# Dealing a channel mixing out to four 32-column tiles, and fractional transforms in plain float32 products

## The edit

Four things. The mixing writes 384 of the 512 pixels of each part in its tile as before, and the last 128 pixels of all three parts in the fourth tile, at three places; ScalarE's squares and strip copy read them from there in pieces of their own. The transforms use the channel, T and G as plain float32 operands, one product where there were three; the splits on GpSimd and the low parts on VectorE are gone, and each of T and G is copied by ScalarE once. In the prologue, `transforms_out` is issued ahead of `transforms_in`, ScalarE copies T ahead of the planes, and VectorE does its piece of statistics after the transposed copy. The copy of G waits for the last output transform of the image before.

```diff
@@ -194,10 +194,8 @@
         cur_fft = sb("cur_fft", [N, G])
         cur_w0 = sb("cur_w0", [N, 3, 2, G])
         el = sb("el", [N, 2, N])
-        ghi = sb("ghi", [N, 3, N], F32R)
-        glo = sb("glo", [N, 3, N], F32R)
-        xhi, xlo = sb("xhi", [N, N], F32R), sb("xlo", [N, N], F32R)
-        thi, tlo = sb("thi", [N, 2, N], F32R), sb("tlo", [N, 2, N], F32R)
+        gmat = sb("gmat", [N, 3, N])
+        tsb = sb("tsb", [N, 2, N])
         prow = sb("prow", [2, 2, 3, N])
         pimg = sb("pimg", [N, 4, N])
...
@@ -681,13 +678,11 @@
             def transforms_in(m, c):
                 f = m * S + c
                 if c == 0:
-                    pe.wait_ge(gl_sb, done(m))
-                pe.wait_ge(xs_sb, done(f))
-                pe.wait_ge(tl_sb, before(f))
-                mm(ps_t[:, 0:2 * N], xhi[:, :], ghi[:, 1:3, :], start=True, stop=False)
-                mm(ps_t[:, 0:2 * N], xhi[:, :], glo[:, 1:3, :], start=False, stop=False)
-                mm(ps_t[:, 0:2 * N], xlo[:, :], ghi[:, 1:3, :], start=False, stop=True)\
-                    .then_inc(t_ps, 1)
+                    pe.wait_ge(g_sb, done(m))
+                pe.wait_ge(raw_in[pair_slot(c)], pair_use(m, c) * 32)
+                pe.wait_ge(t_sb, before(f))
+                mm(ps_t[:, 0:2 * N], raw[pair_slot(c)][:, 0, c % 2, :], gmat[:, 1:3, :],
+                   start=True, stop=True).then_inc(t_ps, 1)
 
             def transposes(m, c):
                 f, image = m * S + c, raw[pair_slot(c)][:, 1, c % 2, :]
@@ -702,15 +697,11 @@
                 f = m * S + c
                 if c == 0:
                     pe.wait_ge(row_sb, done(m))
-                pe.wait_ge(tl_sb, done(f))
+                pe.wait_ge(t_sb, done(f))
                 pe.wait_ge(y_sb, before(f))
                 for part in range(2):
-                    cut = slice(1 - part, 3 - part)
-                    mm(ps_y[:, 0:2 * N], thi[:, part, :], ghi[:, cut, :],
-                       start=(part == 0), stop=False)
-                    mm(ps_y[:, 0:2 * N], thi[:, part, :], glo[:, cut, :], start=False, stop=False)
-                    last = mm(ps_y[:, 0:2 * N], tlo[:, part, :], ghi[:, cut, :],
-                              start=False, stop=(part == 1))
+                    last = mm(ps_y[:, 0:2 * N], tsb[:, part, :], gmat[:, 1 - part:3 - part, :],
+                              start=(part == 0), stop=(part == 1))
                 last.then_inc(y_ps, 1)
 
             def conjugates_out(m, c):
@@ -738,16 +729,23 @@
 
             def mixes(n, s, g, k):
                 b, first, slot = n * S + s, is_strip(s, 0), slot_of(k)
-                px = slice(k % 2 * PX, (k % 2 + 1) * PX)
                 pe.wait_ge(mix_in[slot], uses(n, g) * 16)
                 pe.wait_ge(planes_in[slot], uses(n, g) * 48)
                 pe.wait_ge(sq_sb, before(b))
                 pe.wait_ge(fft_sb, before(b))
-                mm(ps_mix[2 * G:3 * G, :], cur_fft[:, :], mixin[slot][:, 1, px],
+                three = slice(k % 2 * PX, k % 2 * PX + 3 * N)
+                fourth = slice(k % 2 * PX + 3 * N, (k % 2 + 1) * PX)
+                mm(ps_mix[2 * G:3 * G, 0:3 * N], cur_fft[:, :], mixin[slot][:, 1, three],
                    start=True, stop=not first)
                 for part in range(2):
-                    last = mm(ps_mix[part * G:(part + 1) * G, :], cur_freq[0:C + NP, part * G:(part + 1) * G],
-                              mixin[slot][0:C + NP, 0, px], start=True, stop=True)
+                    mm(ps_mix[part * G:(part + 1) * G, 0:3 * N], cur_freq[0:C + NP, part * G:(part + 1) * G],
+                       mixin[slot][0:C + NP, 0, three], start=True, stop=True)
+                mm(ps_mix[3 * G:4 * G, 2 * N:3 * N], cur_fft[:, :], mixin[slot][:, 1, fourth],
+                   start=True, stop=True)
+                for part in range(2):
+                    last = mm(ps_mix[3 * G:4 * G, part * N:(part + 1) * N],
+                              cur_freq[0:C + NP, part * G:(part + 1) * G],
+                              mixin[slot][0:C + NP, 0, fourth], start=True, stop=True)
                 if first:
                     last = mm(ps_mix[2 * G:3 * G, 0:N], b1rows[:, :], row0[:, :],
                               start=False, stop=True)
@@ -785,7 +783,7 @@
                     last.then_inc(c2_ps, 1)
 
             def make_g(m):
-                pe.wait_ge(tl_sb, done(m * S - 1))
+                pe.wait_ge(t_sb, done(m * S - 1))
                 pe.wait_ge(el_sb, done(m))
                 mm(ps_t[:, 0:2 * N], ET, el[:, :, :], start=True, stop=True).then_inc(g_ps, 1)
 
...
@@ -886,9 +884,11 @@
                         conjugates_out(*tout)
                         transposes(*tin)
                     else:
+                        if tout is not None and not back:
+                            transforms_out(*tout)
                         if tin is not None:
                             transforms_in(*tin)
-                        if tout is not None:
+                        if tout is not None and back:
                             transforms_out(*tout)
                         if tin is not None:
                             transposes(*tin)
@@ -941,9 +941,10 @@
 
             def copy_g(m):
                 act.wait_ge(g_ps, done(m))
-                act.activation(ghi[:, 1:3, :], ps_t[:, 0:2 * N], ACT.Copy)
-                act.activation(ghi[:, 0, :], ps_t[:, N:2 * N], ACT.Copy, scale=-1.0)\
-                   .then_inc(gh_sb, 1)
+                act.wait_ge(y_ps, done(m * S - 1))
+                act.activation(gmat[:, 1:3, :], ps_t[:, 0:2 * N], ACT.Copy)
+                act.activation(gmat[:, 0, :], ps_t[:, N:2 * N], ACT.Copy, scale=-1.0)\
+                   .then_inc(g_sb, 1)
 
             def raise_half(n, g, turn, i):
                 if i < 2:
...
@@ -996,18 +997,23 @@
                     act.wait_ge(mix_ps, done(b))
                     act.wait_ge(sum_sb, before(b))
                     act.wait_ge(abs_sb, before(b))
-                    act.activation(sq[G:2 * G, 0, :], ps_mix[0:G, :], ACT.Square)
-                    act.activation(sq[G:2 * G, 1, :], ps_mix[G:2 * G, :], ACT.Square)\
-                       .then_inc(sq_sb, 1)
-
-                def high_t(f):
+                    for part in range(2):
+                        act.activation(sq[G:2 * G, part, 0:3 * N], ps_mix[part * G:(part + 1) * G, 0:3 * N],
+                                       ACT.Square)
+                    act.activation(sq[G:2 * G, :, 3 * N:4 * N],
+                                   ps_mix[3 * G:4 * G, 0:2 * N].rearrange("p (a b) -> p a b", a=2),
+                                   ACT.Square).then_inc(sq_sb, 1)
+
+                def keep_t(f):
                     act.wait_ge(t_ps, done(f))
                     act.wait_ge(y_ps, before(f))
-                    act.activation(thi[:, :, :], ps_t[:, 0:2 * N], ACT.Copy).then_inc(th_sb, 1)
+                    act.activation(tsb[:, :, :], ps_t[:, 0:2 * N], ACT.Copy).then_inc(t_sb, 1)
 
                 def fft_strip(b, k):
                     act.wait_ge(win_sb, window_free(b))
-                    act.activation(dr[2 * G:3 * G, k * ROWS:(k + 1) * ROWS, :], strip(ps_mix[2 * G:3 * G, :]),
+                    act.activation(dr[2 * G:3 * G, k * ROWS:k * ROWS + 3, :], strip(ps_mix[2 * G:3 * G, 0:3 * N]),
+                                   ACT.Identity, bias=cur_bf[2 * G:3 * G, 0:1])
+                    act.activation(dr[2 * G:3 * G, k * ROWS + 3, :], ps_mix[3 * G:4 * G, 2 * N:3 * N],
                                    ACT.Identity, bias=cur_bf[2 * G:3 * G, 0:1]).then_inc(fft_sb, 1)
 
                 def magnitudes(b, k):
@@ -1057,18 +1063,21 @@
                         squares(b)
                         fft_strip(b, k)
                     if s < S - 1:
+                        early = not back and tin is not None and s < S - 2
+                        if early:
+                            keep_t(tin[0] * S + tin[1])
                         if tout is not None:
                             planes_out(*tout)
                         if s == S - 2 and ahead:
                             copy_g(q)
-                        if tin is not None and s < S - 2:
-                            high_t(tin[0] * S + tin[1])
+                        if tin is not None and s < S - 2 and not early:
+                            keep_t(tin[0] * S + tin[1])
                         if back:
                             magnitudes(b, k)
                             normalise(n, s + 1, (s + 1) // GROUP, (s + 1) % GROUP)
                         halves_at_end(s)
                         if tin is not None and s == S - 2:
-                            high_t(tin[0] * S + tin[1])
+                            keep_t(tin[0] * S + tin[1])
                     else:
                         if back:
                             magnitudes(b, k)
...
@@ -1106,18 +1115,6 @@
             pool.memset(dr[:, :, :], 0.0).then_inc(border, 1)
```

(64 more changed lines are left out.)

## The computation

```python
Fre = _frft2d(x_05, _frft_mat(H, alpha), _frft_mat(W, alpha))      # fractional Fourier transform, 2-D
Mix = jnp.concatenate([Fre.real, Fre.imag], axis=1)
Mix = _group_conv(Mix, conv05_w[None] * Y[..., None, None], conv05_b, 0)      # 1x1: 64 channels to 64
Fre_out = jax.lax.complex(Mix[:, :C1], Mix[:, C1:])
IFRFT = jnp.abs(_frft2d(Fre_out, _frft_mat(H, -alpha), _frft_mat(W, -alpha))) / (H * W)
...
fre = jnp.fft.rfft2(x_1)
mix = jnp.concatenate([fre.real, fre.imag], axis=1)
mix = _group_conv(mix, conv1_w[None] * Y1[..., None, None], conv1_b, 0)       # 1x1: 64 channels to 64
x_1 = jnp.fft.irfft2(jax.lax.complex(mix[:, :C0], mix[:, C0:]), s=(H, W))
...
out = jnp.concatenate([x_0, IFRFT, x_1], axis=1)
out = jax.lax.conv_general_dilated(out, conv2_w, (1, 1), [(1, 1), (1, 1)], ...) + conv2_b[None, :, None, None]
```

## The kernel as it stood

| quantity | before |
|---|---|
| time, median of 3 (lowest to highest) | 3938.69 us (3928.72 to 3941.45) |
| the profiled execution: time / span | 3942.29 us / 3940.5 us |
| busy share: TensorE / VectorE / ScalarE / GpSimd | 92% / 89% / 71% / 47% |
| mean granted TensorE clock | 0.974 |
| mixing products (L746, L749) | x1024 and x2048 instructions, 608 ns each |
| strip copy of the mixing bank (L1010) / squares (L999, L1000) | 679 ns / 589 and 590 ns |
| ScalarE copy with bias of 128 columns (L1034) | 359 ns |
| split of a channel on GpSimd (L1116, cast) | 345 ns |
| low part of T on VectorE, from 60 to 190 us (L1513) | 423 ns |
| last-convolution products (L766), busy | 1680.9 us |
| TensorE idle before L766, ended by VectorE | 42.7 us |

### One profiled run, no edit

How to read it: one execution, slowest core, us unless ns; L and a number is a source line. 1 busy time by engine, 2 the same in 40 slices (tenths; PEclk the granted TensorE clock), 3 DMA queues, 4 the chain that set the end, 5 groups by cost and what they waited for, 6 DMA issues and landing times. The chain is left out here.

```text
span 3940.5 us, 153302 instructions
## 1 busy us (share of the span) xinstructions
PE 3632.6 (92%) x52140; PEld 2392.3 (61%) x52140; DVE 3496.3 (89%) x8793; ACT 2801.6 (71%) x5882; POOL 1832.4 (47%) x1928
## 2 busy tenths in 40 slices
PE   3679999999999999999999999999999999999887
PEld 2556665666666566665666666566665666666544
DVE  4479998999989999998999989899998999989876
ACT  1377777777767777776777777677776777777774
POOL 1134454554535455454544545455453544545444
PEclk9999999999999999999999999999999999999999
DMA  4578786987869698796978879698786978867764
GB/s 138 170 215 236 208 258 187 262 222 231 244 189 261 181 262 240 209 256 176 267 212 239 243 200 263 179 264 225 227 252 178 264 201 245 241 188 222 198 168 121
DMA packets 798054, 860.76 MB, mean 218 GB/s; under 512 B 63590, under 2 KB 661300, under 8 KB 797172
## 3 DMA queue, kind: packets, MB, share of 16 engines
q1 hardware_dynamic: 797172, 849.82, 76.5%
HBM read 576.81 MB, written 272.76 MB: 216 GB/s over the span
## 5 line engine op out<-in xcount | busy, mean ns | idle before, releaser
L766 PE MATMUL bank<-tb,u 96*32 96x256 f32 x27648 | 1680.9, 388 | 42.9 <-DVE arena L1462 42.7
L1183 POOL TENSOR_TENSOR arena<-arena 32x512 f32<-32x512 f32 x512 | 669.9, 1308 | 1485.3 <-ACT arena L1000 1379.1
L766 PEld LDWEIGHTS bank<-tb,u 96*32 96x32 f32 x27648 | 859.9, 111 | 690.4 <-issue 127.8
L1034 ACT ACTIVATE dr<-bank,b0c 32x128 f32<-32x128 f32 x1024 | 367.9, 359 | 519.5 <-PE bank L735 507.5
L749 PE MATMUL bank<-arena,cur_freq 101*32 101x512 f32 x2048 | 544.4, 608 | 0.0
L746 PE MATMUL bank<-arena,cur_fft 128*32 128x512 f32 x1024 | 538.5, 608 | 0.0
L735 PE MATMUL bank<-arena,cur_w 128*32 128x128 f32 x12288 | 449.4, 280 | 92.3 <-ACT arena L991 42.5
L1142 POOL TENSOR_TENSOR arena<-arena 128x1024 f32<-128x1024 f32 (+1 forms) x193 | 475.3, 2463 | 66.8 <-issue 59.9
L735 PEld LDWEIGHTS bank<-arena,cur_w 128*32 128x32 f32 x12288 | 358.3, 112 | 211.8 <-ACT arena L991 88.9
L1537 DVE TENSOR_SCALAR dr<-bank,b0c 32x128 f32<-32x128 f32 x1024 | 358.3, 350 | 29.7 <-PE bank L735 6.0
L1490 DVE TENSOR_TENSOR arena<-dr 96x384 f32<-96x384 f32 (+1 forms) x513 | 384.7, 750 | 0.0
(11 more groups left out here) (168 smaller groups left out, 7659.8 us busy)
## 6 DMA issues: line engine op xcount, KB each, us to landing
planes<-arena SPq DMA_DIRECT2D x512, 320.0 KB, 4.3
stat_raw<-in_x SPq DMA_DIRECT2D x192, 512.0 KB, 5.0
arena<-planes SPq DMA_DIRECT2D x256, 384.0 KB
arena<-in_x SPq DMA_DIRECT2D x704, 128.0 KB, 4.2
arena<-in_x SPq DMA_DIRECT2D x176, 384.0 KB, 4.6
out<-arena SPq DMA_DIRECT2D x176, 384.0 KB, 3.9
arena<-in_x SPq DMA_DIRECT2D x256, 256.0 KB, 4.0
arena<-planes SPq DMA_DIRECT2D x256, 256.0 KB
```

The lines of the kernel that those rows point to most:

```text
L766: last = mm(bank[j * G:(j + 1) * G, w * 2 * N:(w + 1) * 2 * N], u2[:, m, dw, third * G:(third + 1) * G], tb[:, g % 2, m, 2 * quarter:2 * q ...
L1034: op = act.activation(dr[0:G, k * ROWS + r, :], ps_c0[p, 0:N], ACT.Identity, bias=b0c[0:G, 0:1])
L1183: pool.tensor_tensor(sq[G:2 * G, 0, :], sq[G:2 * G, 0, :], sq[G:2 * G, 1, :], ALU.add).then_inc(sum_sb, 1)
```

## Expected

TensorE was taken to bound the body, ScalarE close behind with 0.27 us of slack. Terms 35 + 40 + 20 - 30 gave 65 us faster, taken as 60: 3879 us, range 3825 to 3950 us.

## Measured

The edit saved 1.5% of the run time.

The changed kernel takes 3881.7 us (median of 4 runs, 3869.51 to 3883.16), the kernel before 3939.7 us (3928.72 to 3941.45): a ratio of 0.9848, 95% interval 0.9825 to 0.9871. The profiled executions had spans of 3940.5 us before and 3867.7 us after, 72.8 us apart. That is 15 us more than the 58.0 us between the medians: the profiled execution after was the fastest of its four, with a granted TensorE clock of 0.987 over the whole of it, where the other three had 0.983 and the kernel before 0.974.

A forecast was written before the change was run, and what follows sets the result against it.

The forecast's parts named there:

- TensorE's own saving: Body, 512 strips: mixing about 0.22 us shorter, transforms 0.15 us longer, so TensorE gains 0.07 us a strip, 35 us.
- ScalarE's loop: Body, 360 strips with two products: extra ScalarE pieces exceed its 0.27 us slack, some 0.08 us each, 30 us back.
- the share of the two helper engines: Body: operations taken off VectorE (0.42 us) and GpSimd (0.8 us) per channel cut TensorE's waits for VectorE, 40 us gained.
- the prologue: Before any strip runs: a channel falls from 3.49 us to about 2.9 us, limited by the stores, 20 us gained.

## Afterwards

### Why the forecast of the time held, and which of its steps did not

The forecast was 60 us faster, at 3879 us; measured were 3881.7 us against 3939.7 us, a ratio of 0.985. That it came out so near is luck, as misses cancelled: TensorE's own saving had the wrong sign, ScalarE's loop cost twice what was put down for it, the share of the two helper engines was larger than forecast and for another reason, and the prologue gave more.

**The main cause: the work taken off GpSimd.** The change takes a cast and a subtraction of 128x128 per channel, 0.8 us, from GpSimd. With those two alone put back the kernel took 3935.2 us, the same as before the change (ratio 1.000, 0.9987 to 1.0012). With VectorE's operations alone put back it took 3899.1 us. It is no wait for their result that costs: with them on memory of their own, where no other engine waits for them, it took 3954.8 us. They act through VectorE, and through it on TensorE. With the two operations back, VectorE was busy 385 us longer at the same number of instructions, and TensorE had 22 us more idle time and lost 31 us more to a lower clock between the first strip and the last image. Where both inputs of a VectorE operation lie in SBUF and a GpSimd operation that reads SBUF has started before it, VectorE's is held until GpSimd's ends. The timelines of VectorE and GpSimd of the kernel before show it:

```profile
2097.78 2.74 DVE L1490 TENSOR_TENSOR arena<-dr 96x384 f32<-96x384 f32 x1
...
2097.73 2.37 POOL L1142 TENSOR_TENSOR arena<-arena 128x1024 f32<-128x1024 f32 x1 [0.40 <-issue]
```

The 96x384 subtraction takes 0.54 us by itself. And the same GpSimd operation in the changed kernel, where it starts 1.12 us ahead of VectorE, which has waited for ScalarE, so that VectorE's first operation of the group (0.42 us by itself) is held for the rest of it:

```profile
2035.24 1.55 DVE L1447 SCALAR_TENSOR_TENSOR arena<-dr 96x256 f32<-96x256 f32 x1 [1.55 <-ACT dr L1021]
...
2034.12 2.39 POOL L1139 TENSOR_TENSOR arena<-arena 128x1024 f32<-128x1024 f32 x1 [0.35 <-POOL arena L1172]
```

One 96x128 addition shows the whole span of it (duration in ns, shortest/median/longest): first the kernel before, then the changed one.

```profile
L1493 DVE TENSOR_TENSOR tb<-arena x513: 274/281/2470, 210.8 to 3903.6; 96x128 f32<-96x128 f32 x171
```

```profile
L1460 DVE TENSOR_TENSOR tb<-arena x513: 273/280/287, 178.5 to 3831.1; 96x128 f32<-96x128 f32 x171
```

A copy from PSUM of 128x256 never took more than 426 ns in the kernel before. Between 1000 and 2400 us I took each VectorE operation's excess over its usual length and gave it to the GpSimd operation that overlapped it longest: 217 us before, 68 us after. Of the 217, the output operations and the sum of squares have 209, the cast and the subtraction 8. So the two operations hold VectorE little themselves there; they push GpSimd's longer ones to a worse moment. With fills of zero in their place, which hold nothing, the kernel still took 3931.0 us. Where they stand matters: placed behind the output operation, the subtraction itself had 38 us of the 122 us of excess in the same stretch, and the kernel took 3948.9 us.

The Trainium skill, SBUF — State Buffer, "Who interferes with whom", states this rule: a VectorE instruction with two SBUF inputs contends with a GpSimd instruction that reads SBUF, and not with one that only writes it. The traces agree: with the fills in GpSimd's order a 96x512 subtraction that started 0.09 us behind a fill kept its 0.68 us, and a 96x128 subtraction that started 0.15 us behind the 2.47 us output operation took 2.46 us, where 0.28 us is usual. The page adds: "Issue order, not op shape, decides who blocks." The trace of the kernel before agrees: of VectorE's operations with two SBUF inputs that overlapped just one of GpSimd's output operations or sums of squares, the 348 that had started first were at most 12 ns longer than usual, and of the 507 that started second 73% were more than 50 ns longer.

**Where a late VectorE costs.** The forecast put 40 us on TensorE's waits for VectorE in the body. The body (from the first strip to the first of the last image) gained 47.9 us, all of it in strips 25 to 31, where the network for the image after the next is computed and TensorE waits for VectorE's small steps. Those waits did shrink: for VectorE from 71 to 12 us there, the making of the matrix G among them. But waits for ScalarE's normalisation rose from 0.4 to 46 us, so that TensorE's idle time in these strips stayed as it was, 111.3 and 109.7 us. What the forecast left out is the clock. Weighting each stretch with one minus the granted clock gives the time lost by it: 57.9 us before and 3.7 us after in strips 25 to 31, which is the whole gain there. In the whole body it is 85.9 us before and 27.1 us after, and TensorE's idle time fell from 154.9 to 132.7 us. In strip 25 of one image a wait of 1.35 us before a tiny product was followed by 48 instructions in 4.48 us instead of 2.80, as part of them ran at 1.2 GHz: the wait cost as much again, and more. Not every wait does. Waits of 0.83 to 1.44 us at that place in 14 images were followed by a loss of 1.4 to 2.9 us in strip 25 in ten of them and by none in four; and in the changed kernel a wait of 1.81 us for ScalarE before strip 30 was followed by none in any of the 14 images that have it. One of them, with the windows view of the strip behind it:

```profile
1997.27 0.86 PE L726 MATMUL bank<-arena,cur_w 128*32 128x128 f32 x24 [1.81 <-ACT arena L992]
```

```profile
1997.30:2005.80 8.50, 7.11 (x99) 1.00 0.90 233
```

What sets the two kinds of wait apart was not tried in a run.

**TensorE's own work: the wrong sign.** Forecast was 0.07 us saved a strip, 35 us in all: 0.22 saved in the mixing, 0.15 added in the transforms. The mixing gave 0.19 and the transforms took 0.21, as three plain products of 256 columns took 0.46 us each, near the upper end of the 0.43 to 0.48 that the same estimate had named. Strips with three products, which TensorE alone sets, went from 7.57 to 7.63 us. In the body, time less idle less lost clock rose by 33 us.

**ScalarE's loop: right in kind, half its size.** Forecast was that the mixing's pieces add 0.43 us against 0.27 us of slack, so that the short strips become ScalarE's, at a price of 0.08 us a strip or 30 us. The pieces did add 0.43 us, but 0.43 less 0.27 is 0.16, not 0.08, and a strip that ScalarE's loop sets cannot have TensorE's 0.07 us as well: the short strips grew by 0.15 us. That they become ScalarE's holds: they take 6.42 us, the next convolution starts 0.06 us after the normalisation, and with the dealt mixing alone added to the kernel before, the strips of 6.27 us took 6.41 although TensorE had only 6.08 us of work. What was not drawn from it: that this uses up the gain of the mixing. Put back to three tiles in the changed kernel, it took 3882.8 us, the same time. The last image, in which a chain of ScalarE's squares, GpSimd's sum, ScalarE's root and normalisation and TensorE's first convolution and mixing sets most strips, was 7.7 us longer than before, which the forecast left out; most of its strips went from 5.71 to 5.79 us, which makes 2.5 us, and where the rest is was not traced.

**The prologue: right in kind, too small.** Forecast were 2.9 us a channel, set by the stores, and 20 us. It gave 32.6 us: three channels of 2.37 us, then one that waits for a store (ScalarE's plane copy, and TensorE's output transform behind it):

```profile
115.69 0.38 ACT L1029 ACTIVATE arena<-bank 128x256 f32<-128x256 f32 x1 [1.17 <-DMA planes<-arena]
...
116.22 1.10 PE L703 MATMUL bank<-gmat,tsb 128*128 128x256 f32 x4 [1.34 <-ACT arena L1029]
```

Some 2.7 us on average. With the old order of the prologue put back the kernel took 3890.4 us, a channel took 3.25 us and 14.8 us of the 32.6 were lost. Of the other 17.8 us, the step from 3.49 to 3.25 us a channel makes some 8 us over 32 channels, an estimate: the chain from one product to the next is shorter without a low part to wait for. The remainder, much of it between the last channels (10.75 us from one to the next before, 6.88 with the old order), was not traced.

**What stays open.** With the two GpSimd operations on memory of their own and behind the output operation, strips 1 to 24 were as short as in the changed kernel (2420.2 us), but strips 25 to 31 and strip 0 kept the whole cost. By the traces that cost is lost clock: 18.7 us in strip 0 of 15 images in the changed kernel and 46.8 us here, 3.7 and 47.4 us in strips 25 to 31. One hold in strip 24 that leads to the wait in strip 25 was shown; what makes the clock fall in strip 0 was not. Lost clock also accounts for the 20 us by which the kernel with the two operations on memory of their own, ahead of the output operation, was slower than with them bound to the channel and to TensorE (78.5 against 58.0 us in the body), but not why the same work loses more there. The plain products were never run alone: that they cost the 33 us in the body is what is left over after idle time and lost clock, not a measurement.

### What to carry to other kernels

Count a helper engine's operations also for what they push back: 0.8 us a strip on a GpSimd that was 47% busy decided 54 us here, as it moved longer operations beside VectorE's all-SBUF ones. Read TensorE's idle time and its granted clock stretch by stretch, as a wait can be paid twice, once idle and once at the lower clock: in strips 25 to 31 the idle time did not change and the lost clock fell by 54 us. Shortening the busiest engine by 0.2 us a strip is worth nothing when the next engine has 0.27 us of slack and the change gives it 0.43 us more to do.

### What the runs showed of the hardware

- A VectorE operation held by GpSimd shows as a long operation, not as a wait: 96x128 additions of 0.28 us stood in the trace of the kernel before with up to 2.47 us. A high busy share of VectorE, 89% here, can hide that; the shortest, median and longest duration of one line tell it.
- Of VectorE's operations with two SBUF inputs, those that started before the overlapping operation of GpSimd kept their length (348 of them, at most 12 ns longer), and those that started during it were mostly held.
- Fills on GpSimd (0.55 us for 128x540) left VectorE's operations with two SBUF inputs at their length, also the 209 that started during one.
- Three products of 128 columns (six instructions) in the fourth 32-column tile ran beside one of 384 in each of the other three: the mixing took 0.77 us in all, against 0.96 for three of 512.
- TensorE's clock was granted at 0.83 over a strip of 10.3 us with an idle gap of 1.35 us in it, and at 1.00 over the same strip with a gap of 0.19 us. The same gap of 1.35 us was followed by no loss in other images, and a gap of 1.81 us before another strip by none in any of 14.
